# Two layers of cross-attention: layer 0's score maxima taken in the context stage by row-tiled products, both attentions by pairs of heads

### Which function is being tuned?

```python
# layer 0: 16 heads of 32; layer 1: 8 heads of 64; D = 512, 2048 keys, softmax over the keys
q = layernorm(q_x, ln_q_g, ln_q_b) @ Wq.T
kv = layernorm(kv_x, ln_kv_g, ln_kv_b) @ Wkv.T
attn = softmax(einsum('bhqd,bhkd->bhqk', q, k) * scale)
out = einsum('bhqk,bhkd->bhqd', attn, v)
x = q_x + out @ Wo.T + bo
x = x + silu(x @ W1.T + b1) @ W2.T + b2
# layer 1
x = layernorm(builder_state); base_n = layernorm(base_state)
x = residual + mha(x, base_n)          # the same context rows, 8 heads of 64
U = (layernorm(x) @ W_in.T + b_in) @ Bmat
s = silu(s @ A.T) + u_t                # a scan over the tokens
x = residual + states @ Cmat + mod
```

### Which lines change?

In layer 0 the maxima of all four blocks are now made in the context stage. The four heads of a block are multiplied by four products of 32 rows each, on different rows of TensorE and with the high parts alone, into four banks of PSUM, and one VectorE operation of 1080 elements folds the four into the kept tile. The context has one such set of four banks, one bank in place of two for turning tokens, and the same three banks of accumulators. There are 64 such steps, with transposes behind each 16: one in each group from the ninth on, two in each of the last groups. In the attentions, a pair of heads shares a buffer of two banks, and one ScalarE instruction takes the exponential of both. Layer 0 has three such buffers and no maxima; layer 1 has two for scores and one for maxima, which go by key tiles of both heads with one fold. Layer 0 sums its exponentials on VectorE, not on GpSimd, with fewer sums by products with ones (10 units in all, 18 before); layer 1 has them in 10 units (8 before). The buffers of exponentials are six, not four, and the key slots of layer 0 eight, not ten. Parts of the diff that only move memory, semaphores and loads are left out.

```diff
-        self.FIRST_AT, self.FIRST_END = at((self.K1, 2, 3)), len(self.groups) - 3
+        tiles = [("max", g, (b - 1) * RT + t) for b in range(1, self.NB) for g in range(2) for t in range(RT)]
+        self.steps = tiles + [(kind, g, 0) for g in range(2) for kind in ("turn", "row")]
+        for g in range(2, KC):
+            self.steps += [("max", g, kt) for kt in range(KT)] + [("turn", g, 0), ("row", g, 0)]
+        self.TOPS_AT, self.TWO_AT = at((self.V0, 1, 0)), at((self.V1, 1, 0))
+        each = [self.TOPS_AT + k for k in range(len(tiles))]
+        each += [each[-1] + 1 + i // 2 for i in range(4)]
+        while len(each) < len(self.steps):
+            j = each[-1]
+            each.append(j if j >= self.TWO_AT and each.count(j) < 2 else j + 1)
+        self.tops_at = {j: [k for k, i in enumerate(each) if i == j] for j in sorted(set(each))}
+        self.rows_laid = [k + 1 for k, step in enumerate(self.steps) if step[0] == "row"]
...
-            self.turned = [c.bank(f"turned{i}") for i in range(2)]
+            self.turned = c.bank("turned")
             self.acc = [c.bank(f"acc{i}") for i in range(self.BANKS)]
-            self.beta_ps = c.bank("beta_ps")
-            self.first_banks = [c.bank(f"first{i}") for i in range(2)]
+            self.top_banks = c.bank("tops", 4)[:, :].rearrange("p (n t) -> p n t", n=4)
+            self.beta_ps = self.top_banks[:, 0, TB - self.NW * KC:TB]
...
+    def high_of(self, j):
+        n, b, m = self.groups[j]
+        if n == self.Q:
+            return self.q_high[:, m, :]
+        if n == self.K0:
+            return self.keys_of(m, b)
+        return self.out_hi[:, self.nth(j) % self.COLS, :]
...
+        def fold(k):
+            kind, g, kt = self.steps[k]
+            dve.wait_ge(self.tops_full, k + 1)
+            if kind == "max":
+                kept = self.folds[g % 2][:, :].rearrange("p (n t) -> p n t", t=TQ)
+                given = self.top_banks[:, :, 0:TQ]
+                if kt == 0:
+                    dve.tensor_copy(kept, given).then_inc(self.tops_free, 1)
+                else:
+                    wait(dve, self.tops_free, k)
+                    dve.tensor_tensor(kept, kept, given, ALU.max).then_inc(self.tops_free, 1)
+            elif kind == "turn":
+                given = self.top_banks[0:MT0, 1:KC, 0:3 * P].rearrange("q n (i k) -> q n i k", k=P)
+                dve.tensor_reduce(self.top[:, :].rearrange("q (n i) -> q n i", i=3), given, AX.X, ALU.max).then_inc(self.tops_free, 1)
+            else:
+                rows = self.first.top_rows
+                dve.tensor_copy(rows[:, g, :], self.top_banks[0:rows.shape[0], 0, 0:MT0]).then_inc(self.tops_free, 1)
...
-            for i, x in enumerate(self.first_steps(j)):
-                if i == 2 and j > self.FIRST_AT:
-                    low_group(j - 1)
-                self.first.fold(dve, 0, x, self.first_banks)
-            if not len(self.first_steps(j)):
-                if len(self.first_steps(j - 1)):
-                    low_group(j - 1)
-                low_group(j)
+            if j:
+                low_group(j - 1)
+            for k in self.tops_at.get(j, []):
+                fold(k)
...
-                if b == 0:
-                    wait(pe, self.scaled_done, kc - 1)
-                else:
-                    pe.wait_ge(self.lo_done, KC * b + kc - 1)
+                if b == 1:
+                    pe.wait_ge(self.scaled_done, kc + 1)
+                elif b > 1:
+                    pe.wait_ge(self.lo_done, KC * b + kc)
                 for t in range(tiles):
-                    ins = pe.transpose(self.turned[kc % 2][:, t * rows:(t + 1) * rows], x[:, t, kc * P:(kc + 1) * P],
+                    ins = pe.transpose(self.turned_bank(b, kc)[:, t * rows:(t + 1) * rows], x[:, t, kc * P:(kc + 1) * P],
                                        K.ident[0:rows, 0:rows])
                 ins.then_inc(self.turned_done, 1)
...
+        def top_step(k):
+            kind, g, kt = self.steps[k]
+            if k == 0:
+                pe.wait_ge(self.lo_done, 2 * KC)
+            wait(pe, self.tops_free, k)
+            if kind == "max":
+                b, t = kt // RT + 1, kt % RT
+                pe.wait_ge(self.hi_ready, self.nth(self.groups.index((self.K0, b, g))) + 1)
+                for h in range(P // HD0):
+                    rows = slice(h * HD0, (h + 1) * HD0)
+                    ins = pe.matmul(self.top_banks[:, h, 0:TQ], self.keys_of(g, b)[rows, t * P:(t + 1) * P],
+                                    self.q_high[rows, g, :], start=True, stop=True)
+            elif kind == "turn":
+                for i in range(P // HD0 * TQ // MT0):
+                    ins = pe.transpose(self.top_banks[0:MT0, 1 + i // 3, i % 3 * P:(i % 3 + 1) * P],
+                                       self.folds[g % 2][:, i * MT0:(i + 1) * MT0], K.ident[:, :])
+            else:
+                ins = pe.transpose(self.top_banks[0:P // HD0 * TQ // MT0, 0, 0:MT0], self.top[:, :], K.ident[0:MT0, 0:MT0])
+            ins.then_inc(self.tops_full, 1)
         pe.wait_ge(self.made, 1)
...
-            firsts = self.first_steps(j)
+            tops = self.tops_at.get(j, [])
             for kc in range(KC):
-                for x in firsts[kc:kc + 1]:
-                    self.first.product(pe, 0, x, self.first_banks)
+                if j in self.beta_at and kc == KC - 1:
+                    pe.wait_ge(self.bias_kept, self.beta_at[j])
+                    for k in tops:
+                        top_step(k)
+                elif j not in self.beta_at and kc % 2:
+                    for k in tops[kc // 2:kc // 2 + 1]:
+                        top_step(k)
+                if kc == KC // 2 and b_turned > 1:
+                    turn(b_turned, turned[1:])
                 if self.is_rows(j):
                     parts = split3([x[:, kc, m * P:(m + 1) * P] for x in tokens],
...
 LAYER0 = Layer(H0, HD0, [(97, [(0, "hi"), (32, "lo"), (64, "hi")], [(0, "hi"), (32, "hi"), (64, "lo")], 96)], 96,
-               pe_units=((4, 8, 12), (1, 3, 5, 7, 9, 11, 13, 14, 15)),
-               lag=1, values_after=(2, 3), steps_from=(2, 0))
+               pe_units=((9, 13), (9, 13, 14, 15)), lag=2, ahead=0,
+               buffers=6, slots=8, early=6, sums_by_vector=True)
 LAYER1 = Layer(H1, HD1, [(128, [(0, "hi"), (64, "hi")], [(0, "hi"), (64, "lo")], None),
                          (96, [(0, "lo")], [(0, "hi")], 64)], 128,
-               pe_units=((), (1, 3, 5, 7, 9, 11, 13, 15)),
-               lag=2, values_after=(0, 1), steps_from=(2, 0))
+               pe_units=((9, 13), (9, 11, 13, 15)), lag=2, ahead=4,
+               buffers=6, slots=6, early=3, sums_by_vector=False)
...
-    NBUF = 4
-    SCORES = 3
-    RING = 3
-    FIRST_SLOTS = 4
+    PAIRS = 3
...
-        self.steps = []
-        for h in range(0, NH, 2):
-            for kt in range(KT):
-                self.steps += [("max", h, kt), ("max", h + 1, kt)]
-                if h and kt in (2, 3):
-                    self.steps.append(("turn", h - 4 + kt, 0))
-        self.steps += [("turn", NH - 2, 0), ("turn", NH - 1, 0), ("shift", 0, 0)]
+        self.NP = NH // 2
+        self.steps = ([("max", pair, kt) for pair in range(self.NP) for kt in range(KT)]
+                      + [("turn", pair, 0) for pair in range(self.NP)] + [("row", 0, 0)])
         self.USES = len(self.steps)
+        self.AHEAD = layer.ahead
+        self.BEFORE = self.USES + self.AHEAD
+        self.TILES = NH * TQ // MT1
         self.RECIP_UNITS = range(self.S_UNIT + 2, self.S_UNIT + 2 + self.CHUNKS)
...
+    def block_steps(self, n, u, before):
+        if n == KC - 1 or not self.first_here(before):
+        maxima, units = self.NP * KT, KT - 4
+        first = self.USES * (n + 1)
+        if u < units:
+            left = maxima - self.AHEAD
+            return list(range(first + self.AHEAD + left * u // units, first + self.AHEAD + left * (u + 1) // units))
+        if u == units:
+            return list(range(first + maxima, first + maxima + self.NP))
+        behind = first + self.USES
+        coming = [behind + i for i in range(self.AHEAD) if n + 2 < KC]
+        return [[behind - 1] + coming[0:1], coming[1:2], coming[2:]][u - units - 1]
+    def ring(self, before):
+        return self.pairs[:-1] if self.first_here(before) else self.pairs
+    def step_banks(self, at):
+        return self.pairs[at % self.PAIRS if at < self.BEFORE else -1]
...
-                for h in range(NH):
-                    act.wait_ge(self.scores_ready, NH * U + h + 1)
-                    if h == 0:
+                for pair in range(NP):
+                    X = NP * U + pair
+                    act.wait_ge(self.scores_ready, X + 1)
+                    if pair == 0:
                         wait(act, self.pv_done, U - self.NBUF + 1)
                         wait(act, self.pooled, self.pooled_upto(n, u - self.NBUF))
```

(132 more changed lines are left out.)

250 lines of the change are left out of this document (104 added, 146 removed).

### What does the profiler show before the change?

The page is one execution under the profiler, slowest core; times in us unless marked ns, Lnnn a source line. Parts: engine busy times, 40 slices in busy tenths (PEclk is TensorE's granted clock), DMA queues, the critical chain, the costliest instruction groups (busy, mean ns, idle before and its releaser), DMA issues.

```text
span 657.8 us, 10168 instructions; the slowest of 8 cores (646.6 to 657.8 us)
## 1 busy us (share of the span) xinstructions
PE 572.6 (87%) x3583; PEld 441.8 (67%) x3583; DVE 332.2 (50%) x731; ACT 258.6 (39%) x639; POOL 284.3 (43%) x201
## 2 busy tenths in 40 slices
PE   1799999997999969999999998899788999999653
PEld 1678778886888846667665568898645676667532
DVE  4762453313665007758688363474453565752402
ACT  3333423312211225556566746552103454453240
POOL 1563050120051015688787824562143877862210
PEclk9899999997999988999999998988857999999855
DMA  8548546596899353064340306789188593100001
GB/s 232 145 144 234 182 150 204 173 235 224 225 270 226 110 133 73 1 146 113 86 140 2 129 1 174 251 191 226 57 218 182 113 202 127 58 3 0 10 0 38
DMA packets 49397, 89.26 MB, mean 136 GB/s; under 512 B 4847, under 2 KB 25455, under 8 KB 45181
## 3 DMA queue, kind: packets, MB, share of 16 engines
q1 hardware_dynamic: 49341, 88.55, 49.2%
HBM read 60.58 MB, written 27.93 MB: 135 GB/s over the span
## 4 chain that ended last, share of the span: by engine, by line
PE 71%; DMA 9%; DVE 9%; ACT 3%; issue 3%; POOL 2%; SPq 1%; POOLq 1%; DVEq 0%; ACTq 0%
PE ctx_acc L666 22%; PE att_outs L1125 11%; PE att_scores L1171 10%; PE att_small L1053 9%; DMA ffn_raw<-w2T 2%; PE ffn_y L1436 2%; DMA ctx_x_in<-ctx 2%; PE recur_z L1892 2%; PE ffn_z L1423 2%; POOL ffn_w_lo L1321 2%; PE out_acc L1228 2%; PE att_small L1171 1%; DMA ctx_w_raw<-wq0T 1%; DMA k_lo<-ctx_out_lo 1%; PE ctx_turned L631 1%
## 5 line engine op out<-in xcount | busy, mean ns | idle before, releaser
L1016 POOL TENSOR_TENSOR att_sums<-att_sums,att_probs 128x540 f32<-128x540 f32 (+1 forms) x86 | 160.5, 1867 | 50.0 <-ACT att_probs L986 44.7
L986 ACT ACTIVATE att_probs<-att_scores 128x270 f32<-128x270 f32 x347 | 123.7, 400 | 99.0 <-PE att_scores L1171 95.7
L1031 DVE TENSOR_TENSOR att_fold<-att_fold,att_small 128x270 f32<-128x270 f32 x300 | 110.5, 429 | 45.2 <-PE att_small L1053 45.1
L1171 PE MATMUL att_scores<-att_q_stack,att_k_stack 97*128 97x270 f32 (+1 forms) x463 | 112.3, 308 | 4.7 <-DMA att_q_stack<-att_top_row 2.3
L1053 PE MATMUL att_small<-att_q_stack,att_k_stack 96*128 96x270 f32 (+1 forms) x320 | 102.9, 364 | 11.2 <-DMA att_q_stack<-q_lo 4.5
L1053 PEld LDWEIGHTS att_small<-att_q_stack,att_k_stack 96*128 96x128 f32 (+1 forms) x320 | 61.6, 199 | 46.3 <-DVE att_fold L1031 18.1
L1171 PEld LDWEIGHTS att_scores<-att_q_stack,att_k_stack 97*128 97x128 f32 (+1 forms) x463 | 78.7, 194 | 17.1 <-issue 7.9
L1125 PE MATMUL att_outs<-att_probs,att_v 128*32 128x270 f32 (+1 forms) x768 | 75.6, 407 | 0.0
L666 PE MATMUL ctx_acc<-ctx_x_hi,ctx_w_hi 128*128 128x512 f32 x128 | 51.5, 402 | 4.5 <-DVE ctx_out_lo L525 4.5
L666 PE MATMUL ctx_acc<-ctx_w_hi,ctx_x_hi 128*128 128x512 f32 x128 | 51.6, 403 | 2.6 <-DVE ctx_out_lo L525 2.6
L604 ACT ACTIVATE ctx_out_hi<-ctx_acc,kept_bias 128x512 fp32r<-128x512 f32 x32 | 21.8, 689 | 78.4 <-PE ctx_acc L666 62.4
(11 more groups left out here) (235 smaller groups left out, 1002.0 us busy)
## 6 DMA issues: line engine op xcount, KB each, us to landing
k_hi<-ctx_out_hi SPq DMA_DIRECT2D x32, 256.0 KB, 2.6
k_lo<-ctx_out_lo SPq DMA_DIRECT2D x32, 256.0 KB, 2.8
v<-ctx_out_rows SPq DMA_DIRECT2D x32, 256.0 KB, 3.4
att_k_stack<-k_hi SPq DMA_DIRECT2D x32, 256.0 KB, 6.3
att_v<-v SPq DMA_DIRECT2D x8, 1024.0 KB, 9.4
att_k_stack<-k_hi SPq DMA_DIRECT2D x16, 512.0 KB, 10.9
ctx_x_in<-ctx SPq DMA_DIRECT2D x4, 1024.0 KB, 7.2
att_k_stack<-k_lo SPq DMA_DIRECT2D x16, 256.0 KB, 5.8
```

Of the source, the lines that this page charges most:

```text
L986: act.activation(self.probs[:, U % self.NBUF, h * TQ:(h + 1) * TQ], self.scores_bank(NH * U + h), ACT.Exp, scale=layer.scale).then_inc(sel ...
L1016: pool.tensor_tensor(acc, old, self.probs[:, (KT * n + u) % self.NBUF, :], ALU.add).then_inc(self.pooled, 1)
L1031: dve.tensor_tensor(fold, fold, bank[:, 0:TQ], ALU.max).then_inc(self.small_free, 1)
L1171: ins = pe.matmul(self.scores_bank(X), k_st[s][0:rows, u * P:(u + 1) * P], q_st[s][0:rows, h, :], start=(s == 0), stop=(s == len(layer.sta ...
```

### How fast was the old version?

| What | Before |
| --- | --- |
| time, median of three | 658.05 us (657.68 to 660.17) |
| span of the profiled core | 657.8 us |
| context stage, about | 20 to 240 us |
| attention of layer 0, about | 240 to 386 us |
| attention of layer 1, about | 504 to 600 us |
| TensorE busy | 572.6 us (87%) |
| VectorE busy | 332.2 us (50%) |
| ScalarE busy | 258.6 us (39%) |
| GpSimd busy | 284.3 us (43%) |
| DMA, mean | 136 GB/s |

### What did the forecast say?

The prediction took TensorE's stream as the bound in both places. From 658 us it took 36 us for layer 0's attention and 2 us for layer 1's, and added 19 us for the context: 639 us, range 622 to 660 us.

### Did it help?

New time over old: 1.0163, so slower.

| | Before | After |
| --- | --- | --- |
| time, median | 659.70 us | 672.78 us (668.05 to 714.63) |
| ratio, after to before | | 1.0163 (95% interval 1.0119 to 1.0206) |
| span of the profiled core | 657.8 us | 666.2 us |

The change made the kernel slower by 1.6%, about 11 us. The profiled run of the changed kernel took 668.05 us, the lowest of its times, and the two traces show 8.4 us of the loss.

The account below looks back on a forecast made before the run.

Parts of the forecast that it names:

- Layer 0's attention: Attention of layer 0: a unit falls from 2.35 us (1.80 us in the last block) to 1.65 us, saving 36 us.
- The price of a set of row tiles: Context stage: 64 sets of four narrow products at 0.25 us a set cost 16 us, 18 us with transposes.
- TensorE's waits in the context: Context stage: VectorE nearly full, each set waits for the fold before, 10 us of TensorE's waits.
- What went out of the context: Context stage: 64 maximum products and their transposes go, some 9 us at 0.13 us a product.
- the forecast loss of 19 us: Context stage: the net of products removed, narrow products added and TensorE's waits, 19 us lost.
- Layer 1: Attention of layer 1: pairs relieve ScalarE and VectorE, a single buffer for maxima costs some of it, 2 us saved.
- The other side: Row tiles in series (33 us), VectorE delays: context loses 45 us, attention gains only 30 us, 671 us; slower given 0.13.
- A reading of the profile: Layer 0's attention before the change: VectorE, ScalarE and GpSimd mostly wait for TensorE, which is busy 87% of the span.

### Why was the prediction wrong?

Forecast were 639 us (622 to 660 us); the kernel took 672.8 us, 1.0163 times the kernel before. The change gave in layer 0's attention what it was to give, and lost more than that elsewhere. The main cause is the context stage, and in it the price of the 64 sets of row tiles (four products of 32 rows each, on different rows of TensorE), 33 us where 16 us were forecast. The stage ended 40.2 us later (first exponential of layer 0 at 280.0 us, before at 239.8 us), and that nearly used up the 43.4 us that the attention behind it won. Layer 1's attention took 8.8 us more, and the stretch between them 4.2 us more.

Point by point:

- **Layer 0's attention: right.** A unit without maximum products was forecast at 1.65 us, from the last block's 1.80 us; between its first and last exponential the attention took 102.1 us for 64 units, 1.60 us each. The forecast saving was 36 us, the measured one 43.4 us; 4.5 us of it is one wait of TensorE for a DMA of queries, at 246 us in the kernel before, which the changed kernel has no more. 0.62 us for an exponential of 540 elements (measured 0.628 us) held. VectorE's sum took 1.27 us, below the stated bound of 1.5 us.
- **The price of a set of row tiles: this step failed in its size.** The prediction put 0.25 us on four narrow products, because others, tiled by columns, overlap. The four do overlap, but a set among products over all 128 rows costs 0.52 to 0.53 us, 33 us over 64 sets and not 16 us. With one narrow product in place of four, sets still followed one another by 1.90 us (1.91 us with four); with one product over all 128 rows a set added 0.12 us. So about 0.4 us is paid for the 32-row shape between full ones; half of it is in the step into the set (0.33 us, not 0.23 us) and in the one behind the next full product (0.34 us, not 0.23 us), which are not the set's own. The forecast 0.25 us is near the pace of the column-tiled sets where they stand in a row: at the end of layer 0's attention two such sets start 0.45 us ahead of the next two (382.83 and 383.28 us in the changed kernel), 0.22 us a set. It had no term for going to the other shape and back. The Trainium skill states that changing the tiling mode drains TensorE ("TensorEngine Tiling (Array Packing)", Key Properties). These runs agree as far as a cost at the change goes, and show what it comes to here. By an estimate from the 0.12 us of the one product over all rows, four untiled ones in series, 0.5 us, would have been no dearer than the four tiles: the steps from the large products to the small ones and back ate what the packing gave.
- **TensorE's waits in the context: the right size for a wrong reason, by luck.** 10 us were put down to a VectorE that is too full. All waits of TensorE in the stage rose from 12.0 us to 22.0 us; 15.8 us of them were for folds, 12.0 us in two. With three quarters of the folds' work taken out of VectorE, 10.1 us of waits were left; with the statistics of the next tokens done one group later, and no work taken out, 5.4 us were left and the kernel was 8.7 us faster than the changed one. VectorE stood idle, 6.8 us at the longest and 12.5 us in two, at an instruction whose data a DMA had not yet brought, with the fold behind it in program order. The kernel before had the same idle time on VectorE (12.9 us for that DMA), and TensorE, which could go on through three accumulators, waited 7.1 us for low parts, 3.6 us at the longest. The change put a fold, for which TensorE waits already at the next set, behind that old wait. After each long wait TensorE's clock was at its lower level for some 3 to 4 us more (full products 0.43 us apart, not 0.23 us), but the kernel before had as much of the lower level in this stage, 10.2 us.
- **What went out of the context** (9 us of maximum products) was about right by the same 0.13 us a product. 33 us of sets, 10 us more of TensorE's waits and about 4 us of transposes (2 us were forecast), less those 9 us, are 38 us; the other 2 us of the 40.2 us are not itemized. Against the forecast loss of 19 us nearly all of the difference is the sets.
- **Layer 1: this step failed in its sign.** The prediction had it win 2 us, with "a single buffer for maxima costs some of it"; it lost 8.8 us. TensorE waited 22 times, 9.3 us in all, for the fold of two heads to free the one buffer, with the score products behind it in its order; before, with three buffers of one head each, it waited 1.6 us in 2. With each half of the buffer freed by its own fold the waits fell to 2.1 us and layer 1's attention from 107.4 us to 102.8 us. The relief of ScalarE and VectorE gained nothing that shows. The 4.2 us that the halves did not bring back are open; TensorE's idle time was then 4.4 us, where it was 3.8 us before, so they are not waits.
- **Between the attentions nothing was forecast.** The output projection began 3.1 us earlier than before (383.92 us against 386.97 us), but the means behind the feed-forward stage at 453.84 us, where it was 453.74 us; on the chain of waits stand loads of the second weight matrix, the second and third of 9.1 and 7.9 us. They were not started later (the first on the chain at 398.71 us against 401.78 us), and TensorE waited 2.0 us longer for ScalarE's part of the feed-forward stage (6.0 us against 4.0 us); what took the 3 us back was not tested. The other 1 us of the 4.2 us was lost behind those means, ahead of layer 1's first exponential.
- **The other side** of the prediction, 671 us, named the right stage; its reason, row tiles one behind the other, was wrong, and that its price, 33 us, is also what the change of shape costs is chance. That its total is near the measured time is luck as well: it had the context lose 45 us, layer 0's attention gain 30 us and layer 1 gain 2 us, where the runs have 40 us lost, 43 us gained and 13 us lost in and ahead of layer 1's attention.
- **A reading of the profile.** GpSimd was said to wait mostly for TensorE in layer 0's attention. From 260 to 340 us it was busy for 60.1 us with sums of exponentials and idle for 18.5 us before them, nearly all of it for ScalarE's exponentials. Nothing in the sum hung on it.

### What carries over to other kernels?

Price packed small products by where they stand: a set of row tiles between full-size products pays for going to the other shape and back (0.4 us here), so leave it in the full shape, or pack several sets in a row. The second is not shown for row tiles, as no run had two sets in a row; sets tiled by columns, which stand in a row in the attentions, follow one another by 0.22 us. Before an instruction that another engine will wait for is added to an engine's order, look at what that engine already waits for ahead of it; a wait that costs nothing today is handed on once a single buffer depends on it. And where a fold frees the only buffer of a product that stands ahead of the main stream, split the fold and free the buffer by halves rather than making the instruction larger (here 107.4 us became 102.8 us).

### What did the runs show of the hardware?

- One 32-row product between products over 128 rows costs TensorE's stream 0.52 us and four of them on different rows 0.53 us; a product over all rows of the same length costs 0.12 us.
- VectorE's fold of 1080 elements from four banks of PSUM took 1.27 us, and that of 540 elements 0.72 us, where 270 took 0.43 us: the longer form saves only about 0.15 us an instruction.
- After TensorE's waits of 6.6 and 5.4 us full products came 0.43 us apart and not 0.23 us, for 4.3 us and 2.7 us.
